# State decayed at a block's head, y rounded ahead of the softplus, time steps in two parts, the first tile scaled bank by bank

## The chip, the cores and the metric

The kernel runs on one core of a Trainium2 chip, in one launch. The metric is the device time of that launch in microseconds. Before the change it is 2535.38 us, the median of three runs (2534.57 to 2541.51).

## The reference

The reference is one transformer-like layer in float32 on 2 sequences of 2048 tokens of width 512: a feed-forward half step, a state-space layer and the same feed-forward half step again. The feed-forward part is a mixture of 64 experts (4 per token, 64 places per expert) with two shared experts beside it. The change lies in the state-space layer alone, whose core is this:

```
h = x * rsqrt(mean(x*x) + 1e-6) * norm_scale          # x is already layer-normalized
proj = h @ in_proj_w                                    # gate 1024, ssm_in 1024, dt_raw 8, B 128, C 128
ssm_in = silu(causal_conv4(ssm_in) + conv_bias)
dt = softplus(dt_raw + dt_bias);  A = -exp(A_log)
y = ssd_scan(A, B, C, dt, ssm_in)                       # 8 heads of 128, state 128 x 128 per head
y = (y + D * ssm_in) * silu(gate)
out = residual + y @ out_proj_w
```

The scan gives, for each token, a sum over earlier tokens of the decayed product of C, B, the time step dt and the input, and it can be cut into tiles of any length: inside a tile as a masked product, and from tile to tile by a state that is decayed and added to.

## The kernel before

The kernel has three phases with a barrier between them: `ffn` "a", `mamba`, `ffn` "b". The change touches `mamba` (from L927), which takes the stretch of the span from about 760 to 1760 us. It walks 16 blocks of 256 tokens (`NM`), each of two tiles of 128 tokens (`TM`). Each engine has its own hand-written program, an in-order queue, and the engines meet only through semaphores. Projections and output products are made in three parts, of rounded values (`_hi`) and their rests (`_lo`).

TensorE (PE), one block, in this order (`block_`, L1398): two convolution-input projections `ssm_part(0)`, `ssm_part(1)`; the cumulative sums of the log decays `cumulate` (L1312), which need `la` from VectorE and, as their PSUM bank is that of `ssm_part(0)`, that ScalarE has copied this one out (`ab`, L1282); the second tile's output product `out_product(n-1, 1)` of the block before; the other projections with `b_by_c` and `spread` among them; the gate projections. Then it transposes the first tile of x into PSUM (`x_to_tokens(n, 0)`, L1343, eight transposes of one head each into the two banks `p_x`), transposes h of the next block (`turn`, L1271), and transposes the second tile into the same two banks, once VectorE has read the first. After that follow y of the first tile (`y_product`, L1355, which multiplies two operands into the same sums for each head), the state product of the first tile, the head of the next block's projections, y and state of the second tile, `to_tokens` (the next block's time steps, token by token) and `out_product(n, 0)`.

VectorE (DVE) convolves (L1541), makes the masks and differences, the next block's norm statistics, copies the last three columns of the convolution input to its front (the halo, L1626), normalizes h (`norm_apply`, L1475), scales the transposed x with the time step into `xdt` (`times_dt`, L1549), adds the skip part to y, gates it, adds the state (`add_state`, L1578), and makes `y_lo` (`halves`, L1573). `time_steps` (L1499) is in one piece: the raw time step plus bias and minus its magnitude, a wait for ScalarE's softplus, then `dt` and `la`.

ScalarE (ACT) copies products out of PSUM, makes the exponentials and silu, and rounds y into `y_hi` (L1248). `y_hi` is one buffer for both tiles, so the second tile's rounding waits for the first tile's `out_product`. Between the two roundings stands `softplus` (L1156) of the next block: the copy of the token product, a wait for VectorE, Exp, Ln. Exp, Ln and Silu each need a table that is loaded ahead of them. The first convolution job of the next block (`ssm_job(0)`, L1165) waits for `y_lo` of the second tile.

GpSimd (POOL) multiplies `cdec` for both tiles (L1086), issues the accumulating DMA that adds the second half of the feed-forward result (`add_odd`, L1078), makes the inverse deviations (`inv_std`, L1073), decays the state (`decay_state`, L1094) and scales the inputs for it (`decay_inputs`, L1100). SP loads and stores x; the change does not touch it.

Of the kernel before, what the change touches and what calls it, by code (L numbers as in the profile page):

```python
# [5 lines left out]
ALU = mybir.AluOpType  # L6
# [7 lines left out]
P = 128  # L14
# [40 lines left out]
DI, NH, DS, CONV = 1024, 8, 128, 4  # L55
HP = DI // NH
CI = DI // P
BM = 256
NM = T // BM
# [8 lines left out]
def is_(n, value):  # L68

    return isinstance(n, int) and n == value  # L70
# [856 lines left out]
def mamba(nc, c, s, src, dst, ins):  # L927
# [24 lines left out]
    with ExitStack() as ctx:  # L952
# [6 lines left out]
        def sem(name):  # L959
            return s(f"m_{name}")  # L960
# [54 lines left out]
        diff_ready, decay_exp, decay_ready = sem("diff_ready"), sem("decay_exp"), sem("decay_ready")  # L1015
        tap_ready, conv_ready, halo_ready, xt_ready, gate_ready = (
            sem("tap_ready"), sem("conv_ready"), sem("halo_ready"), sem("xt_ready"), sem("gate_ready"))
        xtr_full, xdt_ready, xs_ready = sem("xtr_full"), sem("xdt_ready"), sem("xs_ready")
        y_full, y_read, y_gated, y_hi_ready, y_ready = (
            sem("y_full"), sem("y_read"), sem("y_gated"), sem("y_hi_ready"), sem("y_ready"))  # L1020
        s_full, state_dec_ready, state_ready = sem("s_full"), sem("state_dec_ready"), sem("state_ready")
# [18 lines left out]
        with nc.Block() as block:  # L1040
# [28 lines left out]
            @block.gpsimd  # L1069
            def _(pool):  # L1070
                g = nc.gpsimd

                def inv_std(n):  # L1073
                    pool.wait_ge(var_ready, n + 1)
                    g.tensor_tensor(inv2[:], var2[:], c.neg_half[:, 0:2 * TM].rearrange("p (a j) -> p a j", a=2),
                                    ALU.pow).then_inc(inv_ready, 1)

                def add_odd(n):  # L1078
                    u = n % XM
                    pool.wait_ge(x_loaded[u], n // XM * 16 + 16)  # L1080
                    pool.dma_start(x[u][:], odd_b[n], accum_op=ALU.add).then_inc(x_added[u], 16)

                def block_(n):
                    for j in range(TM):
                        pool.wait_ge(cdec_exp, n * TM + j + 1)
                        g.tensor_tensor(cdec[j][:], cdec[j][:],  # L1086
                                        ct[:, j * P:(j + 1) * P].unsqueeze(1).to_broadcast([P, NH, P]),
                                        ALU.mult).then_inc(cdec_ready, 1)
                    if n + 2 < NM:
                        add_odd(n + 2)  # L1090
                    if not is_(n, NM - 1):
                        inv_std(n + 1)

                    def decay_state(j):  # L1094
                        pool.wait_ge(etot_ready, n * TM + j + 1)
                        pool.wait_ge(state_ready, n * TM + j + 1)
                        g.tensor_tensor(state_dec[:], state[:], etot[:, j, :].unsqueeze(2).to_broadcast([P, NH, HP]),
                                        ALU.mult).then_inc(state_dec_ready, 1)

                    def decay_inputs(j):  # L1100
                        wait(pool, s_full, n * TM + j)
                        pool.wait_ge(ends_ready, n + 1)
                        pool.wait_ge(xdt_ready, n * TM + j + 1)
                        g.tensor_tensor(xs[:], xdt[j][:], to_end[:, j, :].unsqueeze(2).to_broadcast([P, NH, HP]),
                                        ALU.mult).then_inc(xs_ready, 1)

                    decay_state(0)
                    decay_inputs(0)
                    decay_inputs(1)
                    decay_state(1)  # L1110
                add_odd(0)
                add_odd(1)

                picks = decay[0][0:CR, 0, 0:NH]
                g.memset(decay[0][0:CR, 0:TM, :], 0.0).then_inc(pick_built, 1)
                for i, first in enumerate((0, LO_AT)):
                    pool.wait_ge(pick_built, i + 1)
                    g.affine_select(out=picks, in_=picks, compare_op=ALU.not_equal, fill=1.0, base=-first,
                                    pattern=[[-1, NH]], channel_multiplier=1).then_inc(pick_built, 1)
                inv_std(0)  # L1120
                for n in range(NM):
                    block_(n)

            @block.scalar
            def _(act):
# [4 lines left out]
                def split(i):  # L1130
                    act.wait_ge(piece_loaded[SLOT_OF[i]], 16 * uses(i))
                    for at, hi, _, scale in piece(i)[2]:
                        ins_ = a.activation(hi, at, ACT.Identity if scale is not None else ACT.Copy,
                                            **({"scale": scale} if scale is not None else {}))
                    ins_.then_inc(w_hi_done, 1)
# [7 lines left out]
                def copy_job(n, job, out, rows=P):  # L1143
                    act.wait_ge(ab_full, n * JOBS + job + 1)
                    cols = out.free_size()
                    part = ab_of(job)[0:rows, 0:cols]
                    a.activation(out, part if len(out.shape) == 2 else part.rearrange("p (j q) -> p j q", j=out.shape[1]),  # L1147
                                 ACT.Copy).then_inc(ab_free, 1)
# [4 lines left out]
                    copy_job(n, J_C, ct[:, :])  # L1153
                    copy_job(n, J_B, bt[:, :])

                def softplus(n):  # L1156
                    wait(act, s_full, n * TM)
                    copy_job(n, J_TOK, tok[:, :])
                    act.wait_ge(nabs_ready, n + 1)
                    a.activation(nabs[:], nabs[:], ACT.Exp).then_inc(soft_exp, 1)  # L1160
                    act.wait_ge(soft_exp, n + 1)
                    a.activation(nabs[:], nabs[:], ACT.Ln, bias=c.ones[:, 0:1]).then_inc(soft_ready, 1)

                def block_(n):
# [76 lines left out]
                        turned(n + 1)  # L1241
                        head(n + 1)
                    for j in range(TM):
                        if j == 1 and not is_(n, NM - 1):
                            softplus(n + 1)
                        act.wait_ge(y_gated, n * TM + j + 1)
                        wait(act, out_full, n * TM + j)
                        a.activation(y_hi[:], xt[:, :, j * P:(j + 1) * P], ACT.Copy).then_inc(y_hi_ready, 1)  # L1248
                split(0)
                split(1)  # L1250
                turned(0)
# [3 lines left out]
                a.activation(pick[:], decay[0][0:CR, 0, 0:NH], ACT.Copy).then_inc(pick_ready, 1)  # L1255
                head(0)
                split(3)
                softplus(0)
                for n in range(NM):
                    block_(n)  # L1260
# [2 lines left out]
            def _(pe):  # L1263
# [79 lines left out]
                def x_to_tokens(n, j):  # L1343
                    pe.wait_ge(xt_ready, n * 2 + 2)
                    if j == 0:
                        wait(pe, out_ready, n * TM)
                        pe.wait_ge(ab_free, n * JOBS + J_GATE[3] + 1)
                    else:
                        pe.wait_ge(xdt_ready, n * TM + j)
                    for m in range(CI):  # L1350
                        mm = t.matmul(heads(p_x)[:, m, :], xt[:, m, j * P:(j + 1) * P], c.ident[:],
                                      is_transpose=True, start=True, stop=True)
                    mm.then_inc(xtr_full, 1)
# [84 lines left out]
            def _(dve):  # L1438
# [60 lines left out]
                def time_steps(n):  # L1499

                    dve.wait_ge(ab_free, n * JOBS + J_TOK + 1)
                    link(v.tensor_tensor(dtv[:], dtraw.rearrange("p (j h) -> p j h", j=TM),
                                         dtb[:].unsqueeze(1).to_broadcast([P, TM, NH]), ALU.add))
                    v.scalar_tensor_tensor(nabs[:], dtv[:], -1.0, dtv[:], ALU.mult, ALU.min).then_inc(nabs_ready, 1)
                    dve.wait_ge(soft_ready, n + 1)
                    dve.wait_ge(cr_full, n * TM)
                    link(v.scalar_tensor_tensor(dt[:], dtv[:], 0.0, nabs[:], ALU.max, ALU.add))
                    v.tensor_tensor(la[:], dt[:], a_neg[:].unsqueeze(1).to_broadcast([P, TM, NH]),
                                    ALU.mult).then_inc(la_ready, 1)
# [39 lines left out]
                def times_dt(n, j):  # L1549
                    dve.wait_ge(xtr_full, n * TM + j + 1)  # L1550
                    if is_(n, 0):
                        dve.wait_ge(w_lo_done, N_PIECES)
                    wait(dve, y_full, n * TM)
                    wait(dve, xs_ready, n * TM)
                    v.tensor_tensor(xdt[j][:], heads(p_x), dt[:, j, :].unsqueeze(2).to_broadcast([P, NH, HP]),
                                    ALU.mult).then_inc(xdt_ready, 1)

                def skip_part(n, j):

# [34 lines left out]
                split(2)  # L1594
                split(3)
                time_steps(0)

                for n in range(NM):
                    more = n + 1 < NM
# [38 lines left out]
                    halves(n, 0)  # L1638
                    skip_part(n, 1)
                    gated(n, 1)  # L1640
                    add_state(n, 1)
                    if more:
                        time_steps(n + 1)
                    halves(n, 1)
                add_out(NM - 1, 0)
                add_out(NM - 1, 1)

# [81 lines left out]
```

## Time and profile before

| | |
|---|---|
| median of three runs | 2535.38 us |
| the profiled execution | 2538.31 us |
| its span | 2536.6 us |
| granted clock of TensorE, mean | 0.978 |
| busy share of the span | PE 93%, PEld 82%, DVE 57%, ACT 38%, POOL 27% |

The span runs from the first to the last instruction of the profiled execution; 1.7 us of its time lie around it. PE is TensorE's matmuls, PEld its weight loads, which overlap them. The busy share says which engine has the most to do, not which wait sets the end: an idle time counts only where the bounding engine waits. In the lists a wait is put down to the semaphore that came last.

### The profile page before, as it was taken

How to read it: one execution, taken by the hardware profiler on the slowest of the kernel's cores; microseconds unless marked ns; L12 is line 12 of the kernel's file. 1: busy time of each engine (PE TensorE's matmuls, PEld its weight loads, DVE VectorE, ACT ScalarE, POOL GpSimd, SP SyncE). 2: the span in 40 equal slices, each digit the busy share in tenths (PEclk: the TensorE clock that was granted, in tenths of full speed). 3: DMA queues.
4: the chain of work that ended last, by engine and by line, in shares of the span. 5: the costliest groups of instructions: out<-in, count | busy, mean ns of one | idle time of the engine just before them, and what ended most of it. 6: DMA issues, size and time to landing. Idle time of an engine off the chain costs nothing. (4 is left out here: it accounts for less than half of the span.)

```text
span 2536.6 us, 41905 instructions
## 1 busy us (share of the span) xinstructions
PE 2356.9 (93%) x16736; PEld 2074.9 (82%) x16736; DVE 1437.3 (57%) x3220; ACT 953.7 (38%) x1663; POOL 680.8 (27%) x527
## 2 busy tenths in 40 slices
PE   5999999999985899999999999996799999999996
PEld 4999998777784788888888888885799999777776
DVE  5767752222225677777777777774677774222221
ACT  4333332222225445444444454551433332223320
POOL 1344541111101222322222222221035454111121
PEclk9999999999996999999999999998899999999998
DMA  6734226787724111110111110101344231787868
GB/s 220 226 135 146 72 68 231 231 246 222 218 36 134 42 27 33 26 26 26 26 26 26 26 26 26 34 9 57 123 166 160 97 118 59 235 238 236 249 156 162
DMA packets 102754, 292.82 MB, mean 115 GB/s; under 512 B 22498, under 2 KB 22754, under 8 KB 91872
## 3 DMA queue, kind: packets, MB, share of 16 engines
q1 hardware_dynamic: 54944, 198.35, 22.6%
q0 software_dynamic: 47616, 91.79, 15.5%
q8 instruction: 134, 2.20, 0.4%
q14 instruction: 60, 0.49, 0.1%
HBM read 197.28 MB, written 151.80 MB: 138 GB/s over the span
## 5 line engine op out<-in xcount | busy, mean ns | idle before, releaser
L1267 PE MATMUL m_p_ab<-m_ht_hi,m_wi_hi 128*128 128x256 f32 (+1 forms) x1088 | 319.6, 294 | 15.2 <-ACT m_gate L1147 9.9
L1268 PE MATMUL m_p_ab<-m_ht_lo,m_wi_hi 128*128 128x256 f32 (+1 forms) x1088 | 309.2, 284 | 0.0
L1269 PE MATMUL m_p_ab<-m_ht_hi,m_wi_lo 128*128 128x256 f32 (+1 forms) x1088 | 308.5, 284 | 0.0
L1541 DVE SCALAR_TENSOR_TENSOR m_xt<-m_ssm,m_convw,m_xt 128x256 f32<-128x256 f32 x384 | 213.8, 570 | 39.9 <-ACT m_ssm L1172 30.8
L1267 PEld LDWEIGHTS m_p_ab<-m_ht_hi,m_wi_hi 128*128 128x128 f32 (+1 forms) x1088 | 201.7, 185 | 26.5 <-issue 14.3
L1268 PEld LDWEIGHTS m_p_ab<-m_ht_lo,m_wi_hi 128*128 128x128 f32 (+1 forms) x1088 | 201.5, 185 | 7.9 <-issue 5.1
L1269 PEld LDWEIGHTS m_p_ab<-m_ht_hi,m_wi_lo 128*128 128x128 f32 (+1 forms) x1088 | 201.6, 185 | 2.1
L1086 POOL TENSOR_TENSOR m_cdec<-m_cdec,m_ct 128x1024 f32<-128x1024 f32 x32 | 77.4, 2419 | 448.1 <-ACT m_cdec L1201 448.1
L353 POOL DMA_INDIRECT slot_rows<-hr_a,slot_now_a x128 | 135.8, 1061 | 63.1 <-issue 37.7
L353 POOL DMA_INDIRECT slot_rows<-hr_b,slot_now_b x128 | 134.8, 1053 | 64.1 <-issue 37.7
L557 PE MATMUL p_gate_b<-hts_hi_b,w_hi_b 128*128 128x256 f32 x512 | 148.1, 289 | 1.9 <-DVE hts_lo_b L812 1.9
L557 PE MATMUL p_gate_a<-hts_hi_a,w_hi_a 128*128 128x256 f32 x512 | 147.9, 289 | 2.0 <-DVE hts_lo_a L812 2.0
L557 PE MATMUL p_up_b<-hts_hi_b,w_hi_b 128*128 128x256 f32 x512 | 148.6, 290 | 0.0
L557 PE MATMUL p_up_a<-hts_hi_a,w_hi_a 128*128 128x256 f32 x512 | 148.5, 290 | 0.0
L559 PE MATMUL p_gate_b<-hts_hi_b,w_lo_b 128*128 128x256 f32 x512 | 146.0, 285 | 0.0
L558 PE MATMUL p_gate_b<-hts_lo_b,w_hi_b 128*128 128x256 f32 x512 | 145.9, 285 | 0.0
L558 PE MATMUL p_gate_a<-hts_lo_a,w_hi_a 128*128 128x256 f32 x512 | 145.7, 285 | 0.0
L559 PE MATMUL p_gate_a<-hts_hi_a,w_lo_a 128*128 128x256 f32 x512 | 145.7, 285 | 0.0
L558 PE MATMUL p_up_b<-hts_lo_b,w_hi_b 128*128 128x256 f32 x512 | 145.1, 283 | 0.0
L558 PE MATMUL p_up_a<-hts_lo_a,w_hi_a 128*128 128x256 f32 x512 | 144.9, 283 | 0.0
L559 PE MATMUL p_up_b<-hts_hi_b,w_lo_b 128*128 128x256 f32 x512 | 144.9, 283 | 0.0
L559 PE MATMUL p_up_a<-hts_hi_a,w_lo_a 128*128 128x256 f32 x512 | 144.8, 283 | 0.0
(348 smaller groups left out, 6708.5 us busy)
## 6 DMA issues: line engine op xcount, KB each, us to landing
ew_a<-in_ew SPq DMA_DIRECT2D x32, 1536.0 KB, 7.2
ew_b<-in_ew SPq DMA_DIRECT2D x32, 1536.0 KB, 7.2
after_ffn<-zeros_a POOLq DMA_DIRECT2D x6, 2048.0 KB, 8.0
out<-zeros_b POOLq DMA_DIRECT2D x6, 2048.0 KB, 8.3
slot_rows<-zeros_a POOLq DMA_DIRECT2D x1, 8336.0 KB, 41.3
rows_a<-slot_rows SPq DMA_DIRECT2D x32, 260.5 KB, 8.6
rows_b<-slot_rows SPq DMA_DIRECT2D x32, 260.5 KB, 8.4
xr_a<-in_x SPq DMA_DIRECT2D x8, 1024.0 KB, 5.6
```

The source lines that it names most:

```text
L353: g_.indirect_dma_start(out=xg, out_offset=bass.IndirectOffsetOnAxis(ap=slot_now[r % HR][:, j * K + k:j * K + k + 1], axis=0), in_=hr[r % ...
L557: t.matmul(out, l_hi, r_hi_, start=first, stop=False)
L558: t.matmul(out, l_hi, r_lo_, start=False, stop=False)
L559: return t.matmul(out, l_lo, r_hi_, start=False, stop=last)
L1086: g.tensor_tensor(cdec[j][:], cdec[j][:], ct[:, j * P:(j + 1) * P].unsqueeze(1).to_broadcast([P, NH, P]), ALU.mult).then_inc(cdec_ready, 1)
L1267: t.matmul(out, l_hi, r_hi_, start=first, stop=False)
L1268: t.matmul(out, l_hi, r_lo_, start=False, stop=False)
L1269: return t.matmul(out, l_lo, r_hi_, start=False, stop=last)
L1541: ins_ = v.scalar_tensor_tensor(xt[:, m, :], ssm[:, m, i:i + BM], convw[:, m, i:i + 1], xt[:, m, :], ALU.mult, ALU.add)
```

## The change

GpSimd: `decay_state(0)` moves from behind the two `cdec` products, `add_odd` and `inv_std` to the head of the block. ScalarE: the token copy becomes a function `tokens_out` of its own and stays ahead of the second tile's rounding of y; the rest of `softplus` moves behind that rounding. VectorE: `time_steps` is cut in two; its first part moves ahead of the second tile's `add_state`, the rest, `decay_steps`, behind the second tile's `halves`. `times_dt` of the first tile becomes two instructions of four heads each (one PSUM bank each), and TensorE's transposes of the second tile wait for the first of them ahead of head 0 and for the second ahead of head 4.

```diff
 # GpSimd, block_(n)
+                    decay_state(0)
                     for j in range(TM):
                         pool.wait_ge(cdec_exp, n * TM + j + 1)
...
                     if not is_(n, NM - 1):
                         inv_std(n + 1)
...
-                    decay_state(0)
                     decay_inputs(0)
 # ScalarE
-                def softplus(n):
+                def tokens_out(n):
                     wait(act, s_full, n * TM)
                     copy_job(n, J_TOK, tok[:, :])
+
+                def softplus(n):
                     act.wait_ge(nabs_ready, n + 1)
...
                     for j in range(TM):
-                        if j == 1 and not is_(n, NM - 1):
-                            softplus(n + 1)
+                        more = j == 1 and n + 1 < NM
+                        if more:
+                            tokens_out(n + 1)
                         act.wait_ge(y_gated, n * TM + j + 1)
                         wait(act, out_full, n * TM + j)
                         a.activation(y_hi[:], xt[:, :, j * P:(j + 1) * P], ACT.Copy).then_inc(y_hi_ready, 1)
+                        if more:
+                            softplus(n + 1)
 # TensorE, x_to_tokens(n, j)
                     else:
-                        pe.wait_ge(xdt_ready, n * TM + j)
+                        pe.wait_ge(xdt_half, n + 1)
                     for m in range(CI):
+                        if j == 1 and m == CI // 2:
+                            pe.wait_ge(xdt_ready, n * TM + 1)
 # VectorE
                     v.scalar_tensor_tensor(nabs[:], dtv[:], -1.0, dtv[:], ALU.mult, ALU.min).then_inc(nabs_ready, 1)
+
+                def decay_steps(n):
                     dve.wait_ge(soft_ready, n + 1)
...
-                    v.tensor_tensor(xdt[j][:], heads(p_x), dt[:, j, :].unsqueeze(2).to_broadcast([P, NH, HP]),
-                                    ALU.mult).then_inc(xdt_ready, 1)
+                    parts = [slice(0, NH // 2), slice(NH // 2, NH)] if j == 0 else [slice(0, NH)]
+                    for part in parts:
+                        ins_ = v.tensor_tensor(xdt[j][:, part, :], heads(p_x)[:, part, :],
+                                               dt[:, j, part].unsqueeze(2).to_broadcast([P, NH // len(parts), HP]), ALU.mult)
+                        if j == 0 and part.start == 0:
+                            ins_.then_inc(xdt_half, 1)
+                    ins_.then_inc(xdt_ready, 1)
...
                     gated(n, 1)
-                    add_state(n, 1)
                     if more:
                         time_steps(n + 1)
+                    add_state(n, 1)
                     halves(n, 1)
+                    if more:
+                        decay_steps(n + 1)
```

Ahead of the first block `tokens_out(0)`, `softplus(0)` and `time_steps(0)`, `decay_steps(0)` follow one another as one piece did before.

## Rows read from the trace of the kernel before

**Rows 1.** The page's first part: busy time, share of the span, instructions.
```profile
PE 2356.9 (93%) x16736; PEld 2074.9 (82%) x16736; DVE 1437.3 (57%) x3220; ACT 953.7 (38%) x1663; POOL 680.8 (27%) x527
```

**Rows 2.** Who PE waited for: us in total, times, longest.
```profile
PE m_p_cr L1276 <- DVE m_h L1480: 35.6, 15, 25.3
...
PE m_p_ab L1317 <- ACT m_ssm L1172: 12.7, 16, 2.6
...
PE m_p_x L1351 <- DVE m_xdt L1555: 7.7, 16, 1.4
...
PE m_p_x L1267 <- DVE m_y_lo L1575: 2.5, 1, 2.5
```

**Rows 3.** Timeline of PE, one block: start, duration, [idle before <-releaser].
```profile
1194.72 1.04 PE L1351 MATMUL m_p_x<-ident,m_xt 128*128 128x128 f32 x8
1196.50 1.09 PE L1276 MATMUL m_p_cr<-ident,m_h 128*128 128x128 f32 x8 [0.74 <-DVE m_h L1480]
1198.00 1.06 PE L1351 MATMUL m_p_x<-ident,m_xt 128*128 128x128 f32 x8 [0.40 <-DVE m_xdt L1555]
1198.90 0.39 PE L1363 MATMUL m_p_y<-m_decay,m_xdt 128*128 128x128 f32 x2
...
1224.03 0.37 PE L1317 MATMUL m_p_ab<-m_la,upto 128*128 128x16 f32 x2 [0.68 <-ACT m_ssm L1172]
```

**Rows 4.** Timeline of DVE, the same block.
```profile
1193.67 1.87 DVE L1626 TENSOR_SCALAR m_ssm<-m_ssm,keep 128x24 f32<-128x24 f32 x1
1195.45 0.99 DVE L1480 TENSOR_SCALAR m_h<-m_x,m_mv,m_inv 128x512 f32<-128x512 f32 x2
...
1196.63 1.23 DVE L1555 TENSOR_TENSOR m_xdt<-m_p_x,m_dt 128x1024 f32<-128x1024 f32 x1
...
1230.89 0.69 DVE L1586 TENSOR_TENSOR m_x<-m_p_x,m_x 128x512 f32<-128x512 f32 x1 [3.48 <-PE m_p_x L1269]
```

**Rows 5.** Timeline of POOL, the same block.
```profile
1193.48 2.02 POOL L1097 TENSOR_TENSOR m_state_dec<-m_state,m_etot 128x1024 f32<-128x1024 f32 x1
...
1235.04 2.40 POOL L1086 TENSOR_TENSOR m_cdec<-m_cdec,m_ct 128x1024 f32<-128x1024 f32 x1 [24.45 <-ACT m_cdec L1201]
```

**Rows 6.** The halo copy's line: duration in ns, min/median/max.
```profile
L1626 DVE TENSOR_SCALAR m_ssm<-m_ssm,keep x15: 233/1874/1874, 835.2 to 1664.5; 128x24 f32<-128x24 f32 x15
```

**Rows 7.** Timeline of ACT, the same block.
```profile
1215.31 1.28 ACT L1160 ACT_TABLE_LOAD   x1
1217.56 0.21 ACT L1160 ACTIVATE m_nabs<-m_nabs 128x16 f32<-128x16 f32 x1 [0.96 <-DVE m_nabs L1504]
1217.79 1.28 ACT L1162 ACT_TABLE_LOAD   x1
1219.08 0.31 ACT L1162 ACTIVATE m_nabs<-m_nabs,ones 128x16 f32<-128x16 f32 x1
1220.61 1.06 ACT L1248 ACTIVATE m_y_hi<-m_xt 128x1024 fp32r<-128x1024 f32 x1 [1.22 <-PE m_p_x L1269]
1223.05 0.56 ACT L1170 ACTIVATE m_xt<-m_p_ab,m_convb,m_convw 128x256 f32<-128x256 f32 x1 [1.38 <-DVE m_y_lo L1575]
...
1227.37 0.30 ACT L1188 ACTIVATE m_etot<-m_cum,cut 128x8 f32<-128x8 f32 x1
```

**Rows 8.** Timeline of all engines, the first block.
```profile
795.97 0.31 ACT L1162 ACTIVATE m_nabs<-m_nabs,ones 128x16 f32<-128x16 f32 x1
...
797.15 0.36 PE L1317 MATMUL m_p_ab<-m_la,upto 128*128 128x16 f32 x2 [2.58 <-ACT m_ssm L1172]
```

**Rows 9.** Busy time by stretch; PEclk, third from the end, is the granted clock.
```profile
797.80:811.40 13.60, 11.90 (x54) 11.02 (x53) 12.59 (x34) 11.74 (x30) 2.93 (x1) 0.50 0.40 116
1165.00:1224.00 59.00, 56.78 (x404) 50.72 (x404) 44.87 (x91) 29.05 (x54) 15.58 (x8) 1.00 0.11 27
1754.50:1758.00 3.50, 3.48 (x15) 2.90 (x16) 0.56 (x1) 0.00 (x0) 0.00 (x0) 1.00 0.00 0
1804.80:1808.10 3.30, 2.94 (x12) 2.78 (x13) 0.90 (x2) 0.60 (x1) 0.00 (x0) 0.50 0.95 336
```

More of the change, by code:

```diff
@@ L1017, in mamba @@
             sem("tap_ready"), sem("conv_ready"), sem("halo_ready"), sem("xt_ready"), sem("gate_ready"))
-        xtr_full, xdt_ready, xs_ready = sem("xtr_full"), sem("xdt_ready"), sem("xs_ready")
+        xtr_full, xdt_half, xdt_ready, xs_ready = sem("xtr_full"), sem("xdt_half"), sem("xdt_ready"), sem("xs_ready")
         y_full, y_read, y_gated, y_hi_ready, y_ready = (
@@ L1083, in block_ @@
                 def block_(n):
[L1084 to L1092, printed above, removed]
                     def decay_state(j):
@@ L1107, in block_ @@
                     decay_state(0)
+                    for j in range(TM):
+                        pool.wait_ge(cdec_exp, n * TM + j + 1)
+                        g.tensor_tensor(cdec[j][:], cdec[j][:],
+                                        ct[:, j * P:(j + 1) * P].unsqueeze(1).to_broadcast([P, NH, P]),
+                                        ALU.mult).then_inc(cdec_ready, 1)
+                    if n + 2 < NM:
+                        add_odd(n + 2)
+                    if not is_(n, NM - 1):
+                        inv_std(n + 1)
                     decay_inputs(0)
@@ L1257, in _ @@
                 split(3)
+                tokens_out(0)
                 softplus(0)
@@ L1596, in _ @@
                 time_steps(0)
+                decay_steps(0)
                 for n in range(NM):
```

## The prediction

> **What bounds the kernel now.** I read the page's engine totals first: TensorE is busy for 2356.9 of 2536.6 us [rows 1], so no other engine can bound the span unless it makes TensorE wait. The list of TensorE's waits comes next [rows 2]. In the state-space phase three waits come back in every block: for the normalized rows h (35.6 us, of which 25.3 is the phase's first wait, so 0.74 us in each of 14 blocks), for ScalarE ahead of the cumulative sums (12.7 us in 16) and for xdt (7.7 us in 16, at most 1.4 at once). Without that first wait they hold about 31 us, 1.2% of the span; that is what a reordering could win here. Last I read one block on each engine; the waits' counts say that the blocks from the second on repeat, so one stands for 14, and the times below are those of the block near 1190 to 1250 us.
>
> **State decayed at the head.** GpSimd's 2.02 us product of the state with its decay (L1097) runs at 1193.48 [rows 5]. VectorE's halo copy (L1626) starts at 1193.67 and takes 1.87 us [rows 4] for 24 values per partition; over all blocks it took 0.233 us once and 1.874 in the median [rows 6]. The short one is the block where GpSimd was not in that product yet, so I read the long one as being held until GpSimd ends. Behind it stand both h instructions, done at 1195.45 + 0.99 = 1196.44, and TensorE starts their transposes at 1196.50 [rows 3, 4]. With the product gone h is ready 1.87 - 0.23 = 1.64 us sooner, at 1194.80. By then TensorE is still at the first x transposes: a set of eight takes it 0.90 us (1198.00 to 1198.90), so it is free at 1194.72 + 0.90 = 1195.62 [rows 3], and 0.88 us of the wait goes.
>
> The product itself costs nothing at its new place, I think. It waits for etot, ready at 1227.37 + 0.30 = 1227.67 [rows 7]; GpSimd is idle for the 24.45 us before 1235.04 [rows 5], and VectorE has nothing to be held up in the 3.48 us before 1230.89 [rows 4]. Without that cover it would hold one VectorE instruction by up to 2.02 us. The queue's accumulating DMA and the inverse deviation come after the two cdec products as before.
>
> **First tile in two parts.** xdt of the first tile (1.23 us) starts at 1196.63, as h holds VectorE until then; TensorE starts on the second tile at 1198.00, 0.14 us after its end [rows 3, 4]. In the new order it starts when the first tile's transposes end, 1194.72 + 1.04 + 0.10 = 1195.86. A half has no row of its own; the nearest of that size is the 128x512 addition out of PSUM, 0.69 us [rows 4], where half of 1.23 would be 0.62. I take 0.69: first half done at 1196.55, second at 1197.15 (neighbours overlap by 0.09, as halo copy and h do), plus 0.14 each for TensorE. It is free at 1195.62 + 0.90 = 1196.52, sends four transposes from 1196.69, the last four from 1197.29, and begins y 0.45 later, at 1197.74, where it began at 1198.90. The two edits together win 1.16, say 1.15 us in each of 14 blocks (16.1 us); in the first and last, where no h is held, the halves alone win four transposes, 0.45, less the 0.06 that two halves take longer: 0.4 each. Sum 16.9 us. Bounds: 0, if VectorE's other work fills the space, and 1.14 (0.74 + 0.40) to 1.28 (0.88 + 0.40) per block if all of both waits goes. What is late next is the state ahead of the second tile's y; its chain starts at the end of the first tile's y and moves with it.
>
> **Softplus behind the rounding.** ScalarE's rounding y_hi of the second tile waits for out_product of the first tile, which reads the same buffer: it starts at 1220.61 after an idle 1.22 us "<-PE m_p_x" [rows 7]. The softplus in front of it was over at 1219.08 + 0.31. So y_hi comes no sooner for having passed it: gain 0. But the softplus now begins when y_hi ends, 1220.61 + 1.06 + 0.02 = 1221.69. Its two table loads, which ran while ScalarE had to wait for TensorE anyway, follow: Exp's load sits directly ahead of Exp in the queue and so behind y_hi: 1.28, then 1.52 from Exp's start to Ln's start (1217.56 to 1219.08), so Ln starts at 1224.49 [rows 7]. Queued behind Ln is the next block's first convolution job (L1170, L1172), which started at 1223.05 and must free the PSUM bank for TensorE's cumulative sums. The first block already runs in this order: Ln at 795.97, cumulative sums at 797.15, 1.18 us later, after a wait of 2.58 us [rows 8]. So they start at 1224.49 + 1.18 = 1225.67 instead of 1224.03 [rows 3]: 1.64 us later, a wait of 0.68 + 1.64 = 2.32 us. Nothing hides it: TensorE's queue is in order and out_product and all projections stand behind. In 15 blocks: 24.6 us.
>
> **Time steps in two parts.** VectorE's first part moves ahead of the state's addition, which comes 0.4 us later; its reader on GpSimd waits for etot ten microseconds on: 0. The second part waits for Ln; behind it stand the addition of the first output tile (0.69) and the convolutions, which come about 2 us later where TensorE itself is 1.64 us later. The 3.48 us of idle before 1230.89 [rows 4] take up the difference. The new wait on the half-tile's semaphore is priced above.
>
> **What the longer wait does to the clock.** In the steady blocks the granted clock is 1.00 [rows 9], TensorE at 2.4 GHz. After the first block's 2.58 us wait it fell to 0.50 (1.2 GHz), for 13.6 us [rows 8, 9]; after the one wait of 2.46 us for y_lo in the phase's last out_product [rows 2], which ended at 1754.5, it stayed at 1.00 [rows 9]. 2.32 us lies just below both, so the bounds are 0 and 15 falls. I take 9 of 15, a little over half, because the row that fell is the same wait ahead of the same instructions. The price of one: a stretch of 3.3 us at 0.50 stands at 1804.80 [rows 9], 1.65 us lost; the 13.6 us in the first block lost up to 6.8. Nearest is the short one, since dense products follow here too; with a second stretch after one fall in three I take 2.2 us. 9 x 2.2 = 19.8 us.
>
> The Trainium skill ("TensorE: Matmul & The Clock Gate", Why this matters for your kernels) asks for no idle gap of more than about 3 us between bursts. By that rule 2.32 us would cause no fall; the trace's fall after 2.58 us does not agree, so I keep the falls and make the rule a rival.
>
> **Sum.** +24.6 - 16.9 + 19.8 = +27.5 us. The profiled execution took 2538.31 us (span 2536.6 and 1.7 around it), 2.9 above the median 2535.38; on the median the forecast is 2563 us.
>
> **Rivals.**
> - *The wait grows but the clock holds.* +24.6 - 16.9 = +7.7: 2543 us. For it: the 2.46 us wait. Against: the first block's. Chance 0.20.
> - *Faster: the softplus costs a table load less on the path.* Place: ScalarE between y_hi and the first convolution job. If one of the two loads (1.28 us) ran ahead of y_hi, or were not there, the delay would be 0.36 us a block, 5.4 us, and the wait about 1 us, too short for the clock: 5.4 - 16.9 = -11.5, 2524 us. It decides where the delay falls below 16.9 / 15 = 1.13 us. For it: Exp's load ran at 1215.31, ahead of Exp's own wait until 1217.56. Against: it started only once the copy before it had ended, and there are two loads in every block [rows 7]. The Trainium skill ("ScalarE: Activation LUTs", Table sets) says that one set holds both exp and ln, so that one load serves both; the second load at 1217.79 does not agree. Chance 0.13.
> - *The wins do not come*: another VectorE instruction is held, or ScalarE's gate and the transposed copies set the time of y instead. Then +24.6 + 19.8 = +44.4: 2580 us. Against it: the 0.23 us halo. Chance 0.12.
> - *The clock falls in all blocks*, at 2.2 to 3.4 us: +7.7 + 33 to 51: 2576 to 2594 us. For it: the 13.6 us at half clock. Chance 0.08.
>
> **How the numbers follow.** The forecast has 0.47; its own range, with 5 to 13 falls of 1.65 to 2.6 us, is 2551 to 2576. The range 2541 to 2585 takes in the second case and the one without wins, and leaves out the faster case (0.13) and half of the last (0.04). A measurement of this kernel tells about 0.3% (7.6 us) from no change. 2543 lies on that line, so half of its 0.20 goes to each side: slower 0.47 + 0.12 + 0.08 + 0.10 = 0.77, same 0.10, faster 0.13.
>
> **What would show it.** Right: halo copies of 0.23 us, no wait for h, under 0.2 us for xdt, and 15 waits of 2.3 us ahead of the cumulative sums on ScalarE's ssm copy, with Exp's load starting as y_hi ends; clock digits below 9 in the state-space slices. Wrong: the wait at L1317 stays near 0.7 us, or L1626 stays at 1.87, or the steady blocks keep a clock of 1.00.

## The result and the profile after

The changed kernel takes 2560.7 us (median of nine runs, 2558.63 to 2575.61), the kernel before 2535.77 us beside it (ten runs). The ratio is 1.0100 with a 95% interval of 1.0083 to 1.0117: 25 us slower, where 27.5 were forecast. The profiled execution took 2563.61 us with a span of 2561.7.

First, the list of TensorE's waits in the changed kernel (us in total, times, longest; ... stands for lines left out):

```profile
PE m_p_ab L1322 <- ACT m_ssm L1173: 37.6, 16, 2.6
PE m_p_cr L1281 <- DVE m_h L1487: 25.5, 1, 25.5
...
PE m_p_y L1370 <- DVE m_state L1595: 7.9, 16, 4.4
...
PE m_p_x L1358 <- DVE m_xdt L1566: 0.9, 1, 0.9
```

Against [rows 2], the wait for h is down to the phase's first one, the wait for xdt to the one in the last block, and the wait ahead of the cumulative sums has tripled in total: leaving out the first block's, it is (37.6 - 2.6) / 15 = 2.33 us a block, where it was 0.68 [rows 3]. The moves on TensorE and VectorE, in a block that answers to [rows 3]:

```profile
1208.19 1.03 PE L1358 MATMUL m_p_x<-ident,m_xt 128*128 128x128 f32 x8
1209.06 1.04 PE L1281 MATMUL m_p_cr<-ident,m_h 128*128 128x128 f32 x8
1210.16 1.16 PE L1358 MATMUL m_p_x<-ident,m_xt 128*128 128x128 f32 x8
1211.16 0.39 PE L1370 MATMUL m_p_y<-m_decay,m_xdt 128*128 128x128 f32 x2
...
1237.92 0.37 PE L1322 MATMUL m_p_ab<-m_la,upto 128*128 128x16 f32 x2 [2.33 <-ACT m_ssm L1173]
```

From the first tile's transposes to the start of y it is now 1211.16 - 1208.19 = 2.97 us, where it was 4.18 [rows 3]: 1.21 us won. VectorE in the same block, answering to [rows 4]:

```profile
1207.13 0.23 DVE L1641 TENSOR_SCALAR m_ssm<-m_ssm,keep 128x24 f32<-128x24 f32 x1
1207.27 0.99 DVE L1487 TENSOR_SCALAR m_h<-m_x,m_mv,m_inv 128x512 f32<-128x512 f32 x2
...
1209.32 1.29 DVE L1566 TENSOR_TENSOR m_xdt<-m_p_x,m_dt 128x512 f32<-128x512 f32 x2 [0.91 <-DVE m_one_inv L1490]
...
1237.08 0.17 DVE L1516 SCALAR_TENSOR_TENSOR m_dt<-m_dtv,m_nabs 128x16 f32<-128x16 f32 x1 [1.92 <-ACT m_nabs L1163]
...
1244.80 0.69 DVE L1600 TENSOR_TENSOR m_x<-m_p_x,m_x 128x512 f32<-128x512 f32 x1 [3.34 <-PE m_p_x L1274]
```

The halo copy is short, h is done before TensorE asks for it, and VectorE even waits for the transposes ahead of xdt: the list names an instruction of VectorE's own that was over by then, but TensorE's transposes end at 1208.19 + 1.03 = 1209.22, 0.10 us before xdt starts. The addition at the end still finds VectorE idle for 3.34 us (3.48 before), so the second part of the time steps holds up nothing that counts. GpSimd's product stands in its new place, alone:

```profile
1241.64 1.90 POOL L1087 TENSOR_TENSOR m_state_dec<-m_state,m_etot 128x1024 f32<-128x1024 f32 x1 [18.80 <-ACT m_etot L1189]
```

And ScalarE, answering to [rows 7]:

```profile
1232.84 1.06 ACT L1250 ACTIVATE m_y_hi<-m_xt 128x1024 fp32r<-128x1024 f32 x1 [5.33 <-PE m_p_x L1274]
1233.92 1.28 ACT L1161 ACT_TABLE_LOAD   x1
1235.21 0.22 ACT L1161 ACTIVATE m_nabs<-m_nabs 128x16 f32<-128x16 f32 x1
1235.44 1.28 ACT L1163 ACT_TABLE_LOAD   x1
1236.74 0.31 ACT L1163 ACTIVATE m_nabs<-m_nabs,ones 128x16 f32<-128x16 f32 x1
1236.95 0.55 ACT L1171 ACTIVATE m_xt<-m_p_ab,m_convb,m_convw 128x256 f32<-128x256 f32 x1
```

ScalarE now idles 5.33 us in front of the rounding, still for TensorE, and then runs both table loads, Exp and Ln between the rounding and the convolution job. From the start of y_hi to that of the cumulative sums it is 1237.92 - 1232.84 = 5.08 us; before it was 1224.03 - 1220.61 = 3.42 [rows 3, 7].

The view by stretch shows what came on top; the columns are as in [rows 9], the granted clock third from the end. The stretches are two blocks, from cumulative sums to cumulative sums, a piece of the first one, and all 14 from the second block's to the last one's:

```profile
995.93:1056.79 60.86, 58.28 (x404) 51.89 (x405) 43.00 (x92) 28.74 (x53) 15.47 (x8) 0.97 0.10 27
1056.79:1116.12 59.33, 56.74 (x405) 50.80 (x405) 43.04 (x92) 28.76 (x53) 15.48 (x8) 1.00 0.12 27
998.00:1001.40 3.40, 3.40 (x9) 2.62 (x9) 1.40 (x4) 1.76 (x4) 1.75 (x1) 0.53 0.00 0
874.22:1720.29 846.07, 809.35 (x5656) 721.79 (x5657) 602.76 (x1275) 402.53 (x729) 215.50 (x111) 0.98 0.10 26
```

There are two kinds of block. In the first the clock falls to 1.2 GHz shortly after the wait, for 3.4 us; the block takes 60.86 us. In the second it holds at 2.4 GHz; 59.33 us. The difference, 1.53 us, is the price of one fall. Ten of the 14 blocks between those two marks are of the long kind, and an eleventh fall follows the last mark.

The same 14-block stretch in the kernel before is 823.90 us (870.93 to 1694.83), 58.85 us a block. This measure is used for all runs below, beside the whole time: the kernel before itself scattered from 2534 to 2554 us on two of the chips, and the time from the last output store's issue to the end of the span alone was 14 to 30 us in the profiles, whatever the kernel; neither enters the stretch.

| kernel | 14 blocks | one block | against before | whole time, ratio (95%) |
|---|---|---|---|---|
| before | 823.90 | 58.85 | | |
| changed | 846.07 | 59.33 or 60.87 | +0.48 or +2.02 | 1.0100 (1.0083 to 1.0117) |
| softplus first | 807.00 | 57.64 | -1.21 | 0.9934 (0.9910 to 0.9958) |
| softplus alone | 876.72 | 62.07 or 63.62 | +3.2 or +4.8 | 1.0241 (1.0205 to 1.0277) |
| state alone | 812.99 | 58.07 | -0.78 | 0.9972 (0.9949 to 0.9995) |
| halves alone | 817.84 | 58.42 | -0.43 | 0.9958 (0.9942 to 0.9974) |
| changed, wait filled | 830.13 | 59.30 | +0.45 | 1.0001 (0.9984 to 1.0017) |
| softplus alone, wait filled | 847.51 | 60.54 | +1.69 | 1.0096 (1.0080 to 1.0113) |
| changed, sums inside | 794.80 | 56.77 | -2.08 | 0.9879 (0.9856 to 0.9903) |
| softplus first, sums inside | 794.73 | 56.77 | -2.08 | 0.9868 (0.9846 to 0.9891) |

### The profile page after: what moved, and what is told of

Same layout as the page of the kernel before. It is cut to its first block and busy times, and to the rows that moved or that the text cites. A ratio compares the mean times of both kernels' runs of the same rounds, so it can differ in the third digit from the quotient of the medians.

```text
span 2561.7 us, 41921 instructions
## 1 busy us (share of the span) xinstructions
PE 2374.2 (93%) x16736; PEld 2089.1 (82%) x16736; DVE 1411.2 (55%) x3236; ACT 951.4 (37%) x1663; POOL 679.0 (27%) x527
## 3 DMA queue, kind: packets, MB, share of 16 engines
q0 software_dynamic: 47616, 91.79, 15.4%
## 5 line engine op out<-in xcount | busy, mean ns | idle before, releaser
L1550 DVE SCALAR_TENSOR_TENSOR m_xt<-m_ssm,m_convw,m_xt 128x256 f32<-128x256 f32 x384 | 212.1, 565 | 33.7 <-ACT m_ssm L1173 24.6
L1087 POOL TENSOR_TENSOR m_state_dec<-m_state,m_etot 128x1024 f32<-128x1024 f32 x32 | 61.6, 1926 | 344.9 <-ACT m_etot L1189 307.2
```

The source lines that it names most:

```text
L1550: ins_ = v.scalar_tensor_tensor(xt[:, m, :], ssm[:, m, i:i + BM], convw[:, m, i:i + 1], xt[:, m, :], ALU.mult, ALU.add)
```

## The experiments

**Softplus first.** The changed kernel with one step undone:

```diff
                         if more:
                             tokens_out(n + 1)
+                            softplus(n + 1)
                         act.wait_ge(y_gated, n * TM + j + 1)
                         wait(act, out_full, n * TM + j)
                         a.activation(y_hi[:], xt[:, :, j * P:(j + 1) * P], ACT.Copy).then_inc(y_hi_ready, 1)
-                        if more:
-                            softplus(n + 1)
```

> The changed kernel with ScalarE's softplus back ahead of the second tile's rounding of y; the state's product at the block's head, the halves and the cut time steps stay. Theory A (the loss is the softplus behind the rounding: 1.65 us of wait ahead of the cumulative sums in 15 blocks, and the clock's falls behind that wait; the rest of the change wins 1.15 to 1.2 us a block): 2535.8 - 16.9 = 2519 us, the wait at the cumulative sums back at 0.7 us a block, clock 1.00 in the steady blocks. Theory B (the loss comes from VectorE, whose second part of the time steps holds the output addition and the convolutions up by about 2 us a block): that part stays here, so at least 2550 us.

It is faster than the kernel before: 0.9934, where 2519 / 2535.8 = 0.9934 was expected. The waits and the clock of the steady blocks, from the list of waits and the view by stretch:

```profile
PE m_p_ab L1321 <- ACT m_ssm L1173: 12.6, 16, 2.5
```
```profile
870.00:1700.00 830.00, 815.56 (x5815) 730.75 (x5814) 619.02 (x1308) 417.28 (x756) 222.11 (x114) 1.00 0.11 27
```

The wait is back at (12.6 - 2.5) / 15 = 0.67 us and the clock at 1.00. The cut time steps are still in this kernel, so theory B is ruled out as it was put. Their second part waits for an early softplus again here, though; that its late start costs nothing is seen only in the two runs with the sums inside, below. And y comes no sooner for having passed the softplus. The second tile's rounding waits for TensorE in either place of the softplus; the first line is from this run, the second from the changed kernel, in a block whose clock held:

```profile
1216.23 1.06 ACT L1251 ACTIVATE m_y_hi<-m_xt 128x1024 fp32r<-128x1024 f32 x1 [2.18 <-PE m_p_x L1273]
```
```profile
1111.04 1.06 ACT L1250 ACTIVATE m_y_hi<-m_xt 128x1024 fp32r<-128x1024 f32 x1 [5.31 <-PE m_p_x L1274]
```

From the block's cumulative sums to the rounding it is 1216.23 - 1161.99 = 54.24 us here and 1111.04 - 1056.79 = 54.25 there.

**Softplus alone.** The kernel before with that step and the cut time steps, which it needs; GpSimd and the first tile as before (the diff is ScalarE's and VectorE's time-step part of the change).

> The kernel before with only the softplus moved behind the rounding and the time steps cut in two for it; state product and first tile as before. Theory A: 2535.8 + 24.8 and 11 falls of 1.5 us, 2577 us (2568 to 2584 for 5 to 15 falls); a wait of 2.3 us ahead of the cumulative sums 15 times, and h and xdt still waited for with 0.74 and 0.40 us in 14 blocks. Theory B': the pieces don't add, as a later TensorE no longer waits for h: 2560 us, as with the whole change.

Measured 1.0241, 61 us by the medians and 54.6 by the two profiled executions: neither of the two numbers. The wait is 2.33 us, as expected, and h and xdt are waited for as before:

```profile
PE m_p_ab L1323 <- ACT m_ssm L1174: 37.6, 16, 2.6
PE m_p_cr L1282 <- DVE m_h L1486: 34.7, 15, 24.4
...
PE m_p_x L1357 <- DVE m_xdt L1563: 7.7, 16, 1.4
```

The view by stretch shows a short and a long block, a piece at the start of the long one, and all 14:

```profile
872.53:934.57 62.04, 58.38 (x405) 51.79 (x405) 44.65 (x91) 28.80 (x53) 15.58 (x8) 0.97 0.10 26
934.57:998.24 63.67, 59.98 (x404) 52.94 (x405) 44.67 (x91) 28.81 (x53) 15.59 (x8) 0.95 0.10 26
934.80:941.60 6.80, 6.80 (x21) 5.05 (x21) 3.15 (x8) 2.96 (x9) 0.00 (x0) 0.50 0.00 0
872.53:1749.25 876.72, 824.73 (x5656) 730.90 (x5657) 625.61 (x1261) 403.28 (x729) 217.00 (x111) 0.96 0.10 25
```

No block keeps the full clock. Nine take about 62.07 us, 1.6 above 58.85 + 1.65 = 60.50; five take about 63.62, with the clock at half for 6.8 us instead of 3.4. The same wait that the clock survived in four blocks of the changed kernel is followed by a fall in every block here. So the expectation missed in the number and the length of the falls, unless h and xdt cost more in this order; the run "softplus alone, wait filled" below separates the two.

**State alone.** The kernel before with GpSimd's part of the change only.

> The kernel before with only the state's product of the first tile moved to the block's head. Theory A: the halo copy falls from 1.87 to 0.23 us, h is not waited for, and xdt's wait grows from 0.40 to 0.71 us as its start is now set by the transposes; y starts 0.77 us sooner in 14 blocks: 2535.8 - 10.8 = 2525 us. Theory C (the halo copy is long for a reason of its own, not for GpSimd's product): no change, 2536 us, halo copy 1.87 us.

The halo copy's line (duration in ns, min/median/max) and TensorE's wait for xdt:

```profile
L1625 DVE TENSOR_SCALAR m_ssm<-m_ssm,keep x15: 228/232/234, 836.9 to 1656.3; 128x24 f32<-128x24 f32 x15
```
```profile
PE m_p_x L1350 <- DVE m_xdt L1554: 10.3, 16, 1.4
```

All 15 halo copies are short now. Theory C is ruled out: it was GpSimd's product that held the copy. The block is 0.78 us shorter, where 0.77 was expected; h is waited for once, at the phase's start, and part of the gain returns as a longer wait for xdt, 0.59 us in each steady block (0.40 before, 0.71 expected).

**Halves alone.** The kernel before with the two-part scaling and its two waits only.

> The kernel before with only the first tile's scaling in two parts. Theory A: y starts 0.39 us sooner in 14 blocks, where h is still late, and 0.4 in the other two: 2535.8 - 6.3 = 2529.5 us. Rival: late h sets the time whatever the scaling does, and the second instruction costs 0.1 us a block: 2536 to 2538 us.

```profile
PE m_p_cr L1276 <- DVE m_h L1482: 36.0, 15, 25.7
```

The wait for h stays at (36.0 - 25.7) / 14 = 0.74 us, and the block is still 0.43 us shorter (0.39 expected). 0.78 and 0.43 make 1.21, what both win together in the run with the softplus first: the two add up. The whole times don't show which of the two wins more (0.9972 and 0.9958, with intervals that overlap); the stretch does.

**Changed, wait filled.** Products whose result nobody reads stand in the wait:

```diff
                     ssm_part(1)
+                    if not is_(n, 0):
+                        pe.wait_ge(y_read, n * TM)
+                        for i in range(16):
+                            t.matmul(p_y[:, 0, 0:BM], wi_hi[:, 0, C0:C0 + P], ht_hi[:, 0, :], start=True, stop=True)
                     cumulate(n)
```

> The changed kernel with 16 products of 128x256 that nobody reads (into the PSUM tile of y, which is free by then) in each block from the second on, ahead of the cumulative sums: 1.9 us of work inside the 2.33 us that TensorE waits there. Theory A (11 falls of the granted clock cost 1.5 us each beside the wait): the cumulative sums start as late as before, the clock stays at 1.00 in the steady blocks, and the time falls by 16 to 17 us to 2544 us although there is more work. Theory D (the long blocks are long for another reason, and the clock's falls lie where nothing waits for TensorE): 2558 to 2564 us.

TensorE's timeline in one block, and the steady blocks in the view by stretch:

```profile
1109.86 2.08 PE L1413 MATMUL m_p_y<-m_ht_hi,m_wi_hi 128*128 128x256 f32 x16
1112.35 0.37 PE L1322 MATMUL m_p_ab<-m_la,upto 128*128 128x16 f32 x2 [0.42 <-ACT m_ssm L1173]
```
```profile
874.00:1704.00 830.00, 820.05 (x5881) 737.38 (x5880) 602.95 (x1274) 402.10 (x729) 215.38 (x111) 1.00 0.11 26
```

With 240 products more the kernel is faster than the changed one: all blocks take 59.3 us, what the changed kernel's blocks without a fall take (59.33), and the clock stays at 2.4 GHz. Theory D is ruled out: the clock's falls are what makes the long blocks long. The whole-time ratio, 1.0001, is 0.3% better than the 1.0032 expected; by the stretch it is 6.2 us behind the kernel before (+0.45 us in each of 14 blocks), near the 8 us that were expected of the whole.

**Softplus alone, wait filled.** The same products in the kernel of the second run.

> The kernel before with the softplus moved alone (as in the run of that name, which came out 16 us slower than expected, with the clock low in every block and twice as long in every third), and with the 16 products that nobody reads ahead of the cumulative sums. Theory A (all that it lost beyond 1.65 us a block was the clock): the blocks take 58.85 + 1.65 = 60.5 us, all alike, clock 1.00 in the steady blocks, 2561 us, where the run without the products had blocks of 62.1 and 63.6 us. Rival (the moved softplus collides with h and xdt, which are still late there, so that part of the excess is waiting): blocks of 61 us and more with the clock at 1.00, 2570 us and more.

The view by stretch over the 14 blocks, and the waits for h and xdt:

```profile
872.88:1720.39 847.51, 822.57 (x5881) 737.93 (x5881) 625.71 (x1261) 403.32 (x729) 216.96 (x111) 1.00 0.10 26
```
```profile
PE m_p_cr L1282 <- DVE m_h L1490: 34.7, 15, 24.4
PE m_p_x L1357 <- DVE m_xdt L1567: 7.7, 16, 1.4
```

All blocks take 60.5 us and the whole is 2562.22 us (1.0096), with 2561 expected. h and xdt are waited for exactly as in the run without the products. The rival is ruled out. So the softplus costs 1.69 us a block by its place, and everything beyond that in the second run, (876.72 - 847.51) / 14 = 2.1 us a block, was the clock.

**Sums inside.** If the loss is a wait at the head of an in-order queue, other work placed in front of it hides it. The second tile's output product stood right behind the cumulative sums; now half of it comes ahead of them:

```diff
-                    cumulate(n)
-                    if not is_(n, 0):
-                        out_product(n - 1, 1)
+                    if is_(n, 0):
+                        cumulate(n)
+                    else:
+                        out_product(n - 1, 1, lambda: cumulate(n))
...
                     for m in range(CI):
+                        if between is not None and m == CI // 2:
+                            between()
                         mm = three(p_x[:, j, :], y_hi[:, m, :], y_lo[:, m, :], wo_hi[:, m, :], wo_lo[:, m, :],
```

> The changed kernel with the cumulative sums in the middle of the second tile's output product instead of ahead of it: 12 of its 24 products (2.7 us) then cover the 2.33 us wait. Theory A: the wait goes, with it the falls, and the 0.68 us that the kernel before waited: 2535.8 - 16.9 - 15 x 0.68 = 2509 us. Rival E: the sums come 0.4 us later than in the changed kernel and VectorE's rest of them then holds the spread products up: a new wait of 0.5 to 1 us a block, 2517 to 2524 us.

> The cumulative sums in the middle of the output product, and the softplus back ahead of the rounding. Theory A: once the wait is covered the softplus's place has no price: 2509 us, within 2 us of the kernel with the softplus behind the rounding. Rival B (VectorE's second part of the time steps, 2 us late there, costs time of its own): 3 us or more faster than that kernel.

Measured were 0.9879 (0.9856 to 0.9903) and 0.9868 (0.9846 to 0.9891), where 0.9894 was expected of both: a little better. In both the list of waits names the cumulative sums once, in the first block (here with the softplus first):

```profile
PE m_p_ab L1321 <- ACT m_ssm L1173: 2.6, 1, 2.6
```

The 14 blocks take 794.80 and 794.73 us, 56.77 us each: once the wait is covered it is indifferent where the softplus stands, and rivals E and B are ruled out. That rests on the stretch: the medians of the whole times, 2519.33 and 2512.28 us, are 7 us apart, within the scatter of six runs each (2509 to 2525 and 2507 to 2518), and alone would not have ruled out B. The block is 2.08 us shorter than before, 0.19 more than the wins and the listed wait make (1.21 + 0.68 = 1.89). The second of the two kernels once more, unchanged, on another chip:

> The kernel with the cumulative sums inside the output product and the softplus ahead of the rounding once more, on another chip: 14-block stretch 794.7 us again, and a ratio to the kernel before of 0.987 to 0.990 (2535.8 - 26 us, 2510 us).

2510.1 us against 2538.25 for the kernel before beside it, 0.9893 (0.9877 to 0.9910), and 794.87 us for the 14 blocks. This version is faster than the kernel before and the changed one.

## Why the prediction was right, and which of its terms were off

- **Likeliest case.** It came about: the wait grew and the clock fell in some blocks. 27.5 us more were forecast, 25 measured. By the stretch the parts make the whole: -1.21 us a block for the two wins and +1.69 for the softplus are +0.48, what the blocks without a fall show, and the falls are the rest.
- **Softplus behind the rounding, 24.6 us.** The place, the 2.32 us wait (2.33 measured) and the price hold: 1.64 us a block was forecast; 1.66 was measured on ScalarE (5.08 - 3.42), and 1.69 a block in the run with only this step and the clock held. What the first block showed before the change, the convolution job directly behind Ln, carried over.
- **No gain for y.** With the softplus ahead or behind, the rounding starts at the same distance from the cumulative sums (54.24 and 54.25 us): it had never waited for the softplus.
- **State and halves, 16.9 us.** Forecast 1.15 us a block, measured 1.21, in parts 0.78 and 0.43. Each half of the scaling took 0.69 us, as taken from the nearest row (two overlap and make the 1.29 shown). The 0.05 us between 1.16 and 1.21 come from the wait behind the second half: TensorE took up the last four transposes about 0.06 us after its end, and not 0.14. The free ride of the product in its new place holds.
- **Clock, 19.8 us: the term that was mis-sized.** It was forecast as 9 falls of 2.2 us; it is 11 of 1.53, 16.8 us. The number was guessed between 0 and 15, and the price took in a second stretch after one fall in three, which did not come in the changed kernel. It did come in five blocks of the run with the softplus alone, so the price between 1.65 and twice that was no bad bound, but which of the two applies, and in how many blocks, was not to be had from the rows. The two errors took opposite signs, so that the term came within 3 us is in part luck. The clock term is 1.54 x 10 = 15.4 of the 22.2 us that the 14 blocks lost; the wait less the wins, 0.48 x 14 = 6.7, is the rest. One sign that the prediction named did not show: the profile page's clock digits stay at 9 in the steady blocks, as a fall of 3.4 us is too short for a slice of 64 us.
- **The rivals.** The case in which the clock holds would have been right about the wait and wrong about the time: the run with the wait filled holds it, and lands at +0.45 us a block. The Trainium skill ("TensorE: Matmul & The Clock Gate", Why this matters for your kernels) asks for no idle gap above about 3 us between bursts of matmuls. The trace of the changed kernel does not agree that shorter ones are safe, with a fall after 11 of 15 gaps of 2.33 us. The condition of the faster rival did not come about: both loads lie between the rounding and the convolution job, 1.28 us each.

What stays open is why the clock fell after every wait of 2.33 us in one kernel and after 11 of 15 in another, and why some falls lasted 6.8 us. The kernels here show only that without the long wait the steady blocks have no fall, and what one costs.

## What to carry to other kernels

Before moving an instruction off a chain, ask what the chain's last instruction itself waits for: the rounding waited for TensorE, so the softplus in front of it was free. Behind it, 1.66 of its 3.1 us were paid; the rest ran where the convolution job had waited 1.38 us for `y_lo` anyway [rows 7]. When a wait stands at the head of an in-order queue, look for work right behind it that is ready to run; half of the output product put in front took away the wait, its price in clock, and the question of the softplus's place. And when several edits go in together, look at each in the trace on its own: here two that win 1.21 us a block together were hidden by one that loses more.

## What the runs showed of the hardware

- A VectorE instruction on 24 values per partition took 1.87 us beside a GpSimd product of 128x1024 and 0.23 us without it, in every block after the first. It was not the only one held: in the changed kernel three of the convolution's instructions took 3.54 us beside a `cdec` product of that size (from 1194.71) and 1.53 us without one (from 1247.10). Eight that read PSUM were not held: before the change they took 2.16 us beside such a product (from 1235.09) and 2.15 without (from 1243.60).
- The granted clock fell from 2.4 to 1.2 GHz behind idle times of 2.33 us on TensorE, in 11 of 15 blocks of one kernel and in all 15 of another, and behind those of 0.42 and 0.68 us in none of the steady blocks. A fall cost 1.53 us when it lasted 3.4 us. Sixteen products of no use in the gap took less time than the gap with its falls (59.30 against 60.43 us a block in the mean).
- A listed idle can understate the price of a wait. TensorE's 0.68 us before the cumulative sums counts from the modelled end of the product before it. By the starts it is more: that product started at 1223.07, the sums at 1224.03, 0.96 us on, where the products before follow one another at 0.12: 0.84 us. Taking the wait away shortened the block by 2.08 - 1.21 = 0.87 us.
